# A graph layer with a gated expert layer: the gate-weighted output biases move from TensorE to GpSimd, and the two halves of the gates' weights share one stationary matrix

### What is the reference?

```python
def _L0_ffn_ref(x, Wr, br, W1, b1, g1, be1, m1, v1, W2, b2, g2, be2, m2, v2, Wo, bo):
    def _bn(h, g, b, m, v):
        return g * (h - m) * jax.lax.rsqrt(v + BN_EPS) + b
    feat = jnp.mean(x, axis=0)
    w = jax.nn.softmax(feat @ Wr + br, axis=-1)
    h = jnp.einsum('bfd,edh->bfeh', x, W1) + b1
    h = jax.nn.relu(_bn(h, g1, be1, m1, v1))
    h = jnp.einsum('bfeh,ehk->bfek', h, W2) + b2
    h = jax.nn.relu(_bn(h, g2, be2, m2, v2))
    y = jnp.einsum('bfeh,ehd->bfed', h, Wo) + bo
    return jnp.einsum('bfed,fe->bfd', y, w)
...
x = x + _L0_gnn_ref(_layernorm(x, axis=-1), edge_index, edge_weight, ...)
x = x + _L0_ffn_ref(_layernorm(x, axis=-1)[None], ...)[0]
```

### Which lines change?

The biases are loaded once, copied to all partitions (`bo_all`). For each chunk GpSimd multiplies the eight bias rows by the gates and sums them in `bo_mix`, in 8 products and 7 sums over 128 x 1024 elements; for a chunk after the first it waits until VectorE has added the sum before. VectorE adds `bo_mix` to the rows just before the mix of the chunk's last expert. The gate transposes, the copies of their parts and the bias matmuls (`bias_turn`, `bias`) are gone from TensorE, ScalarE and VectorE. High and low parts of the gates' weights stand in one stationary matrix, in columns 0 to 7 and 32 to 39, so the logits take two passes and not three; the transposes of the logits have 40 rows and not 8, and VectorE's copy out of PSUM becomes a sum over the two bands. The first hunks, left out here, move two small loads and two memsets of the first stage.

```diff
         wr_raw = sb(top, "wr_raw", [P, KC, P])
-        br_col = sb(top, "br_col", [NX, 1])
-        bo_sb = sb(top, "bo_sb", [NX, C])
+        LG = 32
+        br_col = sb(top, "br_col", [LG + NX, 1])
         conv_names = [f"L0_gnn_{n}" for c in "12" for n in (f"c{c}_b2", f"c{c}_g", f"c{c}_b", f"bn{c}_g", f"bn{c}_b")]
...
         EARLY = len(names) * NE
-        Q = 32
-        f_pre, f_tm, f_rest, f_clr = sem("f_pre"), sem("f_tm"), sem("f_rest"), sem("f_clr")
-        PRE_WR, PRE_BO, REST_WR, REST_BO = 3, 5, 1, 2
+        f_pre, f_tm, f_rest = sem("f_pre"), sem("f_tm"), sem("f_rest")
+        PRE_WR, REST_WR = 3, 1
         f_wh, f_wl = sem("f_wh"), sem("f_wl")
...
                     def _(g):
-                        g.memset(gT[:, :].bitcast(fp32), 0.0).then_inc(f_clr, 1)
-                        g.memset(bo3[:, :].bitcast(fp32), 0.0).then_inc(f_clr, 1)
                         g.wait_ge(f_xin, 16 * len(groups(0)))
...
                         g.wait_ge(f_pre, PRE_WR)
-                        g.tensor_tensor(wrl[:, :, :], wr_raw[:, :, :], wrh[:, :, :].bitcast(fp32), ALU.subtract).then_inc(f_rest, 1)
-                        g.wait_ge(f_pre, PRE_BO)
-                        g.wait_ge(f_rest, REST_WR)
-                        g.tensor_tensor(bo3[Q:Q + NX, :], bo_sb[:, :], bo3[0:NX, :].bitcast(fp32), ALU.subtract).then_inc(f_rest, 1)
-                        g.wait_ge(f_rest, REST_BO)
+                        g.tensor_tensor(wr2[:, :, LG:LG + NX], wr_raw[:, :, 0:NX], wr2[:, :, 0:NX].bitcast(fp32),
+                                        ALU.subtract).then_inc(f_rest, 1)
                         split_weights(g, range(EARLY))
...
                         def aside():
-                            g.activation(wrh[:, :, :], wr_raw[:, :, :], ACT.Copy).then_inc(f_pre, 1)
-                            g.wait_ge(f_clr, 2)
-                            for q in (0, 2):
-                                g.activation(bo3[q * Q:q * Q + NX, :], bo_sb[:, :], ACT.Copy).then_inc(f_pre, 1)
+                            g.activation(wr2[:, :, :], wr_raw[:, :, :], ACT.Copy).then_inc(f_pre, 1)
                             g.wait_ge(f_uin, 16)
...
                 gate = [sb(s, f"f_gate{i}", [P, TPC, NX]) for i in range(2)]
-                lgT = sb(s, "f_lgt", [NX, CH])
+                lgT = sb(s, "f_lgt", [LG + NX, CH])
+                bo_all = sb(s, "f_bo", [P, NX, C])
+                bo_part = sb(s, "f_bp", [P, TPC, C])
+                bo_mix = sb(s, "f_bm", [P, TPC, C])
                 p1 = ps(s, "f_p1", [P, KC, CH])
...
                 pm_cols = pm[:, :].rearrange("p (k n) -> p k n", k=KC)
-                pm_lg = pm[:, CH:CH + TPC * NX].rearrange("p (j e) -> p j e", e=NX)
+                pm_lg = pm[:, CH:CH + TPC * 2 * LG].rearrange("p (j e) -> p j e", e=2 * LG)
+                pm_bands = pm[:, CH:CH + TPC * 2 * LG].rearrange("p (j b e) -> p j e b", b=2, e=LG)
                 NS = NCH * NX
...
                 f_gate = sem("f_gates")
-                f_gt, f_ge, f_gl, f_bom, f_ac = sem("f_gts"), sem("f_ge"), sem("f_gl"), sem("f_bom"), sem("f_ac")
+                f_bin, f_bm, f_ba, f_ac = sem("f_bin"), sem("f_bm"), sem("f_ba"), sem("f_ac")
                 f_m = [sem(f"f_m{i}") for i in range(3)]
...
                     c, e = divmod(i, NX)
-                    if step in ("logits", "gate", "bias_turn", "bias", "residual"):
-                        first = {"logits": 0, "gate": 1, "bias_turn": None, "bias": 2, "residual": None}[step]
-                        if i == first:
-                            return 0
-                    if step in ("bias_turn", "bias"):
-                        return c if c > 0 and e == {"bias_turn": 0, "bias": 1}[step] else None
+                    if i == {"logits": 0, "gate": 1}.get(step):
+                        return 0
                     at = {"residual": 2, "rows": 3, "norm": 4, "turn": 5, "logits": 6, "gate": 7}[step]
...
                             load_weight(g, i)
+                        g.dma_start(bo_all[:, :, :], a["L0_ffn_bo"].rearrange("(o e) n -> o e n", o=1).broadcast_to([P, NX, C])).then_inc(
+                            f_bin, 16)
                         for i in range(NS + 2):
...
                         split_weights(g, range(EARLY, NW))
+                        g.wait_ge(f_bin, 16)
+                        for c in range(NCH):
+                            g.wait_ge(f_gate, c + 1)
+                            if c >= 1:
+                                g.wait_ge(f_ac, c)
+                            for e in range(NX):
+                                to = bo_part if e else bo_mix
+                                if e >= 2:
+                                    g.wait_ge(f_ba, (NX - 1) * c + e - 1)
+                                for j, k, r in groups(c):
+                                    ins = g.tensor_tensor(to[0:r, j:j + k, :], bo_all[0:r, e, :].unsqueeze(1).broadcast_to([r, k, C]),
+                                                          gate[c % 2][0:r, j:j + k, e].unsqueeze(2).broadcast_to([r, k, C]), ALU.mult)
+                                ins.then_inc(f_bm, 1)
+                                if e == 0:
+                                    continue
+                                g.wait_ge(f_bm, NX * c + e + 1)
+                                for j, k, r in groups(c):
+                                    ins = g.tensor_tensor(bo_mix[0:r, j:j + k, :], bo_mix[0:r, j:j + k, :], to[0:r, j:j + k, :], ALU.add)
+                                ins.then_inc(f_ba, 1)
...
                                 g.wait_ge(f_lg, c)
-                            g.activation(lgT[:, 0:nodes(c)], pm[0:NX, 0:nodes(c)], ACT.Identity,
+                            g.activation(lgT[:, 0:nodes(c)], pm[0:LG + NX, 0:nodes(c)], ACT.Identity,
                                          bias=br_col[:, :]).then_inc(f_lt, 1)
...
-                        def bias_turn(c):
-                            g.wait_ge(f_gt, c + 1)
-                            if c >= 1:
-                                g.wait_ge(f_bom, c)
-                            for q in range(2):
-                                ins = g.activation(gT[q * Q:q * Q + NX, 0:nodes(c)], pm[0:NX, CH:CH + nodes(c)], ACT.Copy)
-                            ins.then_inc(f_ge, 1)
...
                                     gates(c)
-                                if (c := prep(i, "bias_turn")) is not None:
-                                    bias_turn(c)
                                 if (c := prep(i, "residual")) is not None:
...
                                 hidden(1, p2, i - 1)
-                            if i == 1:
-                                bias_turn(0)
...
                             for j, k, r in groups(c):
-                                ins = g.tensor_copy(lg[0:r, j:j + k, :], pm_lg[0:r, j:j + k, :])
+                                ins = g.tensor_reduce(lg[0:r, j:j + k, :], pm_bands[0:r, j:j + k, 0:NX, :], AX.X, ALU.add)
                             ins.then_inc(f_lg, 1)
...
                             g.wait_ge(f_own, OWN * c + O_RC)
+                            if c >= 2:
+                                g.wait_ge(f_ac, c - 1)
                             for j, k, r in groups(c):
...
-                        def bias_turn(c):
-                            nn = nodes(c)
-                            g.wait_ge(f_ge, c + 1)
-                            g.tensor_tensor(gT[2 * Q:2 * Q + NX, 0:nn], pm[0:NX, CH:CH + nn], gT[0:NX, 0:nn].bitcast(fp32),
-                                            ALU.subtract).then_inc(f_gl, 1)
...
                             X1 = x1[c % 2]
-                            g.wait_ge(f_bom, c + 1)
+                            g.wait_ge(f_ba, (NX - 1) * (c + 1))
+                            g.wait_ge(f_acc, NX * (c + 1) - 1)
                             for j, k, r in groups(c):
-                                ins = g.tensor_tensor(X1[0:r, j:j + k, :], pm_rows[0:r, j:j + k, :], X1[0:r, j:j + k, :], ALU.add)
+                                ins = g.tensor_tensor(X1[0:r, j:j + k, :], bo_mix[0:r, j:j + k, :], X1[0:r, j:j + k, :], ALU.add)
                             ins.then_inc(f_ac, 1)
...
                             if e == 0:
+                                g.wait_ge(f_s, c + 1)
+                            elif e == NX - 1:
+                                bias(c)
                                 g.wait_ge(f_ac, c + 1)
...
                                     gates(c)
-                                if (c := prep(i, "bias_turn")) is not None:
-                                    bias_turn(c)
-                                if (c := prep(i, "bias")) is not None:
-                                    bias(c)
                             if 1 <= i <= NS:
                                 hidden(1, i - 1)
-                            if i == 1:
-                                bias_turn(0)
                             if i >= 2:
...
                             if c >= 1:
```

(46 more changed lines are left out.)

### Where does the old version spend its time?

One profiled execution on the slowest core, in us unless ns is written; L12 is line 12 of the kernel. 1 busy time (PEld: TensorE's weight loads), 2 busy tenths in 40 slices (PEclk: granted clock), 3 DMA queues, 4 the chain that ended last, 5 costly groups with the idle time before them and its releaser, 6 DMA issues. The chain is left out here.

```text
span 5011.4 us, 71651 instructions
## 1 busy us (share of the span) xinstructions
PE 4542.1 (91%) x25891; PEld 3797.7 (76%) x25891; DVE 2746.9 (55%) x6577; ACT 2329.0 (46%) x3935; POOL 2253.7 (45%) x2403
## 2 busy tenths in 40 slices
PE   7779899988999589898989988499999999999999
PEld 6668777777667578666766677388888888888888
DVE  7676677767344763333333333566566656665665
ACT  5755457655111650000000000477777777777777
POOL 1577677766777467777777777500000000000000
PEclk9889999999999899999999999699999999999999
DMA  5579987887665288666766676300000000000000
GB/s 167 169 222 309 285 272 237 258 257 218 236 208 184 79 259 268 216 223 222 246 223 219 213 241 198 110 22 26 18 22 26 26 18 22 26 26 18 22 21 11
DMA packets 538312, 757.01 MB, mean 151 GB/s; under 512 B 166119, under 2 KB 429010, under 8 KB 531557
## 3 DMA queue, kind: packets, MB, share of 16 engines
q1 hardware_dynamic: 423120, 448.05, 27.1%
q0 software_dynamic: 107056, 290.75, 18.4%
q10 hardware_dynamic: 7781, 13.60, 0.8%
HBM read 614.57 MB, written 137.63 MB: 150 GB/s over the span
## 5 line engine op out<-in xcount | busy, mean ns | idle before, releaser
L1047 PE MATMUL pf<-work 128*128 128x288 f32 (+3 forms) x3528 | 1189.3, 474 | 66.2 <-DMA work<-front 66.0
L995 POOL DMA_INDIRECT wst<-h,src_col x1104 | 1070.3, 969 | 346.8 <-issue 326.7
L1047 PEld LDWEIGHTS pf<-work 128*128 128x128 f32 x3528 | 649.3, 196 | 345.1 <-issue 205.0
L1950 DVE TENSOR_TENSOR f_hl<-f_hf,f_hh 128x1024 fp32r<-128x1024 f32 (+1 forms) x400 | 479.9, 1200 | 692.2 <-ACT f_hf L1825 691.6
L1818 ACT ACTIVATE f_hh<-f_p,f_sh,f_sc 128x512 fp32r<-128x512 f32 (+1 forms) x800 | 571.6, 768 | 421.8 <-PE f_p L2046 420.4
L1177 ACT ACTIVATE ah<-agg 128x1024 fp32r<-128x1024 f32 (+1 forms) x50 | 51.9, 1037 | 1523.7 <-DVE agg L1316 1523.0
L1079 PEld LDWEIGHTS ps<-oh,wst 128*128 128x128 f32 x4416 | 568.9, 200 | 186.7 <-DMA wst<-h,src_col 104.2
L1079 PE MATMUL ps<-oh,wst 128*128 128x128 f32 x4416 | 596.1, 287 | 117.1 <-DMA wst<-h,src_col 116.8
L995 POOL DMA_INDIRECT f_xr<-h,src_col x550 | 534.4, 972 | 192.1 <-issue 161.6
L1209 DVE TENSOR_SCALAR oh<-lane,rel_col,ew_col 128x128 f32<-128x128 f32 x2198 | 617.6, 361 | 0.0
L995 POOL DMA_INDIRECT f_u<-h,src_col x544 | 528.1, 971 | 187.1 <-issue 160.7
(11 more groups left out here) (275 smaller groups left out, 7416.3 us busy)
## 6 DMA issues: line engine op xcount, KB each, us to landing
work<-h SPq DMA_DIRECT2D x216, 512.0 KB
work<-front SPq DMA_DIRECT2D x100, 576.0 KB
work<-front SPq DMA_DIRECT2D x50, 1024.0 KB
front<-agg SPq DMA_DIRECT2D x37, 1200.0 KB
work<-front SPq DMA_DIRECT2D x50, 816.0 KB
front<-agg SPq DMA_DIRECT2D x25, 1600.0 KB
wst<-h,src_col POOLq DMA_INDIRECT x1104
a_x<-in_x SPq DMA_DIRECT2D x24, 512.0 KB, 4.5
```

Source lines behind the costliest of these rows:

```text
L995: g.indirect_dma_start(G[t % R], None, h_dram[layer], bass.IndirectOffsetOnAxis(ap=src_col[:, col:col + 1], axis=0)).then_inc(ga[t % R], 16)
L1047: ins = g.matmul(pF[:, k, 0:count * w].rearrange("p (s c) -> p s c", c=w), HB[a % 2][0:r, n, k * P:(k + 1) * P], x, start=b == 0, stop=b = ...
L1950: g.tensor_tensor(hlo[l][q % 2][:, :, 0:nn], hf[l][:, :, 0:nn], hhi[l][q % 2][:, :, 0:nn].bitcast(fp32), ALU.subtract).then_inc(f_lo[l], 1)
```

### How fast was the old version?

| | before |
|---|---|
| three runs, us | 5013.89, 5005.15, 5010.32 |
| profiled execution, its own time, us | 5013.27 |
| its span, us | 5011.4 |
| mean granted TensorE clock | 0.957 |
| TensorE busy | 4542.1 us (91%) |
| VectorE busy | 2746.9 us (55%) |
| ScalarE busy | 2329.0 us (46%) |
| GpSimd busy | 2253.7 us (45%), all of it before 3,250 us |
| chain that ended last | PE 35% of the span: L2046 22%, L2103 11%, L2017 1% |

### Faster or slower?

Change in run time: +5.4%.

The changed kernel takes 5283.6 us, the median of eight runs (5275.9 to 5287.1), against 5012.3 us before (eight runs, 5005.2 to 5015.5). The ratio is 1.0541, with a 95% interval of 1.0530 to 1.0553: 271 us slower. The prediction said 5290 us, in a range of 5070 to 5430.

A forecast was written before the change was run, and what follows sets the result against it. TensorE was taken to bound the stage the change touches. From 5010 us, 33 gained and 320 of new TensorE waits added gave about 5297; the prediction was 5290 us, range 5070 to 5430.

The forecast's parts named there:

- What leaves TensorE: Bias matmuls, a logits pass and gate transposes leave TensorE: 1.2 us a chunk, with first-chunk waits about 33 us gained.
- That VectorE waits once for each GpSimd instruction: In the next chunk's rows and norm, each VectorE operation waits for one GpSimd instruction's end, 2.5 us each.
- That there is no room: VectorE has no slack at rows and norm: the mix freeing p3 ends at 3791.95, the Wo layer starts at 3792.14.
- The size: About 14 us of new TensorE waits in each of 23 chunks, some 320 us.
- The norm's term: Four VectorE operations in the next chunk's norm wait 2.5 us each for GpSimd, adding about 8 us.
- the low parts' share in the rows' step: Low parts, two a step, wait for GpSimd perhaps 1.2 us each.
- The side that did not come true: VectorE waits once per group, slack absorbs it, the gain comes through whole: 4977 us; faster by over 0.2% given 0.14.

The follow-up runs named there:

- The logits' half alone: The kernel before with only the stationary matrix for both halves of the gates' weights and the band sum, biases staying on TensorE: 5005.1 us, ratio 0.9982.

### Why was the prediction right?

**The cause.** The kernel became 271 us slower because GpSimd's new products and sums, which form the gate-weighted bias, run while VectorE prepares the next chunk. Four VectorE operations in the step with the next chunk's rows, four in its norm, and the subtractions for the low parts of the hidden layers (all fp32, from the on-chip memory) can then each be held until a GpSimd instruction of 1.9 to 2.4 us ends: the four of the rows took 2.28 us each in place of 0.35. That delays the mix (the gated Wo product added to the rows), which frees the PSUM buffer of the next Wo layer, and TensorE stands still for 227 us over the stage. The same GpSimd work, held back by two waits so that none of it falls beside the rows, the norm and the gates, takes 5002.8 us, 281 us less than the change as it is and 0.24% under the kernel before (5014.7 us beside it, ratio 0.9976, 0.9966 to 0.9986). So nearly all of the cost comes from the place of the GpSimd work and not from its amount. Some 19 us remain against the kernel with only one GpSimd product a chunk (4983.3 us); in the kernel of 5002.8 us TensorE still waits 18.9 us for the mix.

**What leaves TensorE: right.** The forecast was a gain of 33 us, from the bias matmuls (0.47 us a chunk), a pass of logits (0.46), the gate transposes, and waits in the first chunk. With GpSimd's sum left out but for its first product (and so the biases of seven experts missing from the output), the kernel took 4983.3 us against 5014.2, 31 us less. The logits' half alone gave 9 of them.

**That VectorE waits once for each GpSimd instruction: right.** It was read from a few microseconds at the start of the stage, where GpSimd splits weights: four operations of the norm took 0.98 us each in place of 0.41. In the kernel after, the four of the rows take 9.1 us in place of 1.4, with four GpSimd instructions beside them. Cut into quarters, the same sum (60 operations a chunk, nearly all of 0.84 to 0.89 us on average) brought each of these operations from 2.28 to 0.83 us and the kernel to 5063.8 us. Two engines that merely shared a bandwidth would not have shown this, since the elements were the same and GpSimd was busy for longer. Not every VectorE operation waits: the mix, which has one input in PSUM, took 0.474 us after and 0.476 before, and the norm's statistics, with one input in the on-chip memory, 0.41 us in both, though a GpSimd sum ran beside them. The Trainium skill has a rule for this in SBUF — State Buffer, "SBUF: two separate sides": the port pair that VectorE and GpSimd share is an exclusive lock held for a whole instruction, taken on VectorE's side by operations in a two-port mode or with two inputs in SBUF. The trace agrees in the mix, which did not wait, and in the small subtraction of two tiles in the on-chip memory, which took 1.92 us in place of 0.19 with GpSimd's sum held back only until the norm was done.

**That there is no room: right.** The claim was that VectorE has no slack in the steps with the rows and the norm. In the rows' step of the kernel before, the mix (L1962) ended 1.0 us before the Wo layer (L2103) that needs it, in the norm's step 0.2 us. The rows of that step in the kernel before, VectorE's and then TensorE's:

```profile
3775.08 1.14 DVE L1861 TENSOR_SCALAR f_x<-f_xr,ln 128x256 f32<-128x256 f32 x4
...
3780.29 1.65 DVE L1962 SCALAR_TENSOR_TENSOR f_x<-f_p,f_gate,f_x 128x256 f32<-128x256 f32 x4
```

```profile
3782.94 0.41 PE L2103 MATMUL f_p<-Wo_hi,f_hh 128*128 128x256 f32 x2
```

In a chunk after, TensorE waits 9.55 us there, and over the stage 227 us for the mix. The low parts, two a step, also wait (1.23 us before, 1.45 after on average). In the other steps slack takes up most of that: in the kernel of 5002.8 us they took 1.60 us and TensorE was idle for 12 us of 1400. In the rows' step it does not: the low part between the rows and the mix took 3.36 us in place of 1.22, and the one ahead of the rows 1.87 in place of 1.23.

**The size: right in the sum, with terms that were off.** About 14 us in each of 23 chunks was forecast: 8 us for the rows, 8 us for the norm and perhaps 1.2 us for each low part, less an allowance that was not worked out. The sum with its collisions cost 5283.6 - 4983.3 = 300 us, 13 us a chunk. The terms came out otherwise. The length of a GpSimd instruction was put at 2.5 us, doubled from one of 1.28 us that was called a product and is in fact a subtraction (`W_lo` from `wst` and `W_hi`); the product took 1.90 us and the sum 2.36. The rows grew by 7.7 us (four times 2.28 against 0.35) and the low parts beside them by 2.8 (2.1 and 0.65 us); less the 1.0 us of slack, that is the wait of 9.5 us, which came in 23 chunks. The norm, counted with 8 us like the rows, grew by only 3.8 (1.35 against 0.41 us), since GpSimd is at the end of its chunk by then: its last sum ends at 3873.4 us, and the norm's operations begin at 3869.1. And TensorE's clock was left out. These are the stretches of one chunk after, with the wait and what follows it (us, busy PE, PEld, DVE, ACT, POOL, clock):

```profile
3855.50:3865.50 10.00, 0.58 (x3) 0.14 (x1) 9.86 (x12) 1.89 (x2) 9.77 (x4) 0.79 0.32 106
3865.60:3870.90 5.30, 5.27 (x25) 5.30 (x26) 4.87 (x11) 2.38 (x5) 5.14 (x3) 0.50 0.00 2
3870.90:3873.90 3.00, 3.00 (x13) 2.31 (x12) 3.00 (x4) 0.59 (x1) 2.46 (x2) 0.89 0.00 0
```

After the idle time the 24 Wo matmuls run at a granted clock of 0.50, the lower level (1.2 GHz), and take 5.25 us, from 3865.63 to 3870.88. A step earlier, at the full clock, the same 24 took 2.85 us (3847.52 to 3850.37). The chunk shown is among the slowest: in the 23 chunks with this wait, the layer behind it took 4.2 to 5.3 us, on average 2.0 more than the 2.85. So the wait of 9.55 us costs about 11.5 in the end, and up to 12. The slower TensorE also needs the norm's result later, so the norm's 3.8 us hardly show: TensorE waited for it 0.20 us in this chunk and 19 us over the stage. Together these rows give 227 + 19 + 46 (23 times 2.0) = 292 us, against the 300 measured. The norm's term was far too large, the clock's missing, and the low parts' share in the rows' step too small; these misses nearly cancel, and that the median lies 6 us from the forecast is in part luck.

**The side that did not come true.** The other case was that VectorE would wait once a group and its slack absorb it (4977 us). It fails on the same rows: four operations, four waits, and a slack of at most 1.0 us.

### What carries over to other kernels?

Before moving work to an idle GpSimd, look in the trace for a place where GpSimd is already busy beside VectorE, and compare the same VectorE operations there and elsewhere; the length of one GpSimd instruction, times the number of VectorE operations beside it that stretch so, is the price, and it counts where VectorE's slack ends. If the work must go there, place it by waits in the steps where VectorE has slack, or cut it into short instructions: here 281 and 220 us of the 300 came back. A long wait of TensorE can cost more than its length: behind the wait of 9.55 us the next layer ran at the lower clock for a while and took 1.3 to 2.4 us longer than its 2.85.

### What did the runs show of the hardware?

- A small VectorE operation can wait as long as a large one. With GpSimd's sum held back only until the norm was done (5064.6 us), one of the gates' operations, of 128 x 32 elements, took 1.92 us in place of 0.19, and ScalarE's evictions stood behind it. With the last four GpSimd operations held back until the gates were done too, it took 0.19 again.
- GpSimd waits as well. Its sum of 128 x 1024 took 2.36 us with no long VectorE operation beside it (in the kernel as changed) and about 3.3 us where one of the low parts (1.23 us) ran. The short operations of the rows delayed it little: 2.36 and 2.39 us beside them.
- On GpSimd a product of 128 x 1024 with both inputs broadcast took 1.90 us and a sum of two full tiles 2.36 to 2.39.
- After 9.55 us of idle time in one chunk, TensorE's granted clock was 0.50 for the next 5.3 us. Not every chunk lost as much: after the same wait the layer took 4.2 to 5.3 us. In the kernel with waits of about 2 us (5064.6 us), the mean over 1400 us stayed at 0.99.
